# Written-out orders of the first and last tiles exchanged, transposed queries kept in four buffers, first two fetches of ScalarE swapped

## The chip, the cores and the metric

The kernel runs on one NeuronCore of a Trainium2 chip. The metric is device microseconds (us) of that core for one execution. The kernel before takes 268.44 us, the median of three runs (268.39 to 268.46).

## What is computed

One transformer block with adaptive layer norm, on x of shape 4 x 512 x 256 in f32. Cut to what matters:

```python
mod = (silu(c) @ wmod).reshape(4, 6, 1, 256)
sa, ca, ga, sb, cb, gb = (mod[:, i] for i in range(6))
ga, gb = sign(ga) * maximum(abs(ga), 0.25), sign(gb) * maximum(abs(gb), 0.25)
h = layernorm(x) * (1 + ca) + sa
q, k, v = split(h @ Wqkv)
q, k = rope(rmsnorm(q, q_norm_w)), rope(rmsnorm(k, k_norm_w))       # 16 heads of 16
scores = q @ k.T / 4, causal, at most 127 keys back
x = x + ga * (softmax(scores) @ v) @ Wo
h = layernorm(x) * (1 + cb) + sb
gate = argmax(h @ Wg.T); p = softmax(h @ Wg.T)[gate]                # 8 experts
x = x + gb * 4 * p * (h @ A[gate].T) @ Bw[gate].T                   # rank 64
```

## The kernel before

The 2048 rows are 16 tiles t of 128 rows, four to a batch element. Every tile goes through the same steps. TensorE (PE) transposes, projects and multiplies; VectorE (DVE) takes statistics, masks and maxima out of PSUM, adds residuals and picks the expert; ScalarE (ACT) copies PSUM to SBUF, takes squares and exponentials; GpSimd (POOL) takes inverse roots, applies the rope tables, masks the exponentials and folds the gates into the weights. Each engine has its own list of steps, written out by hand, and works it off strictly in order; semaphores tie the lists together. The order of the work is nothing but these four lists. For tiles 4 to 11 the lists of PE and the others are loops over s; the first tiles and the last ones are written out step by step.

The steps of a tile, with the lines that the profile gives: `x_stats` L952, `x_mean` L958, `x_variance` L1397 and `x_deviation` L1400 (POOL), `x_normed` L963; `x_T` (L273, as every transposition) and `hidden` L665 make hT. `queries_keys` and `values` on PE are L278, as all projections. Then ACT takes `squares` L680, POOL `mean_squares` and `inverse_rms` (L1397, L1400), ACT `queries_keys` L688, POOL `straight` L1434 and `crossed` L1444, DVE `rotated` L977; PE `rotated_T`, ACT `queries_T` L716 and `keys_T` L708. `score_group(t, n)` L346 multiplies the half n of the heads into the PSUM banks 0 to 3, which both halves share: the next group may write only when DVE has subtracted the maxima of the last one. DVE follows with `merge` L988, `maximum` L994 and two `subtract` L1000; PE with `scores_T`, ACT with `exps` L723, POOL with `own` L1457 and `previous` L1451; PE with `heads` (L367, L368), and so on through `heads_back`, `heads_T`, `project_heads`, `residual` L1019, `x1_stats` L1024, `x1_mean` L1030, `x1_variance`, `x1_deviation`, `x1_normed` L1035, `x1_T`, `hidden_moe`, `up`, the choice of the expert (L1045 to L1062), `chosen` L1079, `hidden_T`, `project_down` L428 and `result` L1087.

At the front stand steps that run once. `modulation_rows(which, bank)` L285 multiplies silu(c) with wmod; ACT copies the rows out (L645), `modulation_T` transposes them and `modulation` L653 makes the scales and shifts for every `hidden`. `gate_rows` and `gate_values` make the gates, SP stores them and fetches them back spread over the partitions, and `fold_first` (L1463, L1464, POOL) multiplies them into the output weights; `project_heads(0)` waits for that. `rope_table(j)` (L1095, L1098, DVE) makes the rope table of the j-th tile of a batch element, six instructions each. `fills` (POOL, L1391 to L1394) writes constants. `keep_busy(n, bank)` L436 is n matmuls of ones into a bank that nobody reads; each f32 matmul is two instructions in the profile. ACT's queue fetches x of tile 0 and then the first half of the contraction rows of wmod; SP's queue fetches c, the second half of those rows, and the rest.

## Time and profile before

| | us |
|---|---|
| median of three runs | 268.44 (268.39 to 268.46) |
| the profiled execution | 270.25 |
| its span, first to last instruction | 268.5 |
| TensorE busy | 255.7 (95%) |
| VectorE busy | 214.7 (80%) |
| GpSimd busy | 169.9 (63%) |
| ScalarE busy | 143.8 (54%) |

The profiled execution is 1.8 us longer than the median of the plain runs, and 1.75 us of it lie outside its span. Busy TensorE time includes `keep_busy`. The four lists of work can be followed in the trace by time: each row gives its start, how long the group took, the engine, the line, the tiles and, in brackets, how long the engine was idle before it and what released it.

### The profile page before, as it was taken

What the parts mean: (1) busy time and instruction counts of PE and PEld (TensorE: products, weight loads), DVE (VectorE), ACT (ScalarE), POOL (GpSimd) and SP (SyncE); (2) the same over time, 40 slices, a digit from 0 to 9 for tenths busy, and PEclk for the clock granted to TensorE, in tenths of its full rate; (3) what the DMA queues carried; (4) which work ended last, traced back from release to release, by engine and by line L of the source; (5) the groups of instructions that cost most, each with busy time, mean ns of one, the idle gap of its engine ahead of it and who ended that gap; (6) DMA issues with size and microseconds to landing.
All of it is one profiled execution on the core that took longest, in us unless ns stands there. A gap on an engine that the chain in (4) does not pass through costs nothing. (4 is left out here: it accounts for less than half of the span.)

```text
span 268.5 us, 8390 instructions
## 1 busy us (share of the span) xinstructions
PE 255.7 (95%) x3002; PEld 195.7 (73%) x3002; DVE 214.7 (80%) x439; ACT 143.8 (54%) x394; POOL 169.9 (63%) x298
## 2 busy tenths in 40 slices
PE   7989888999999999999999999999999999997995
PEld 6777565778777777878777777778787777775783
DVE  4478889998988897978889888979898979787432
ACT  2344744555556656565665665564655664633321
POOL 3053999969685567787794668676974576634210
PEclk9999999999999999999999999999999999999999
DMA  6995000000000000000000000000000000000000
GB/s 208 338 361 174 4 2 2 2 0 22 0 22 5 22 0 23 2 20 4 4 22 0 22 4 21 4 22 0 22 4 20 2 22 5 0 23 2 20 22 20
DMA packets 7256, 9.87 MB, mean 37 GB/s; under 512 B 672, under 2 KB 5936, under 8 KB 7088
## 3 DMA queue, kind: packets, MB, share of 16 engines
q1 hardware_dynamic: 6928, 8.94, 10.1%
q8 instruction: 25, 0.41, 0.7%
q10 hardware_dynamic: 288, 0.39, 0.4%
q14 instruction: 15, 0.12, 0.2%
HBM read 7.23 MB, written 2.11 MB: 35 GB/s over the span
## 5 line engine op out<-in xcount | busy, mean ns | idle before, releaser
L1457 POOL TENSOR_SCALAR_AFFINE_SELECT own_p<-expT 128x512 f32<-128x512 f32 x64 | 41.8, 662 | 19.4 <-ACT expT L723 19.4
L723 ACT ACTIVATE expT<-ps 128x512 f32<-128x512 f32 x64 | 37.0, 596 | 24.3 <-PE ps L273 23.5
L1451 POOL TENSOR_SCALAR_AFFINE_SELECT prev_p<-expT 128x512 f32<-128x512 f32 x48 | 32.0, 675 | 26.1 <-ACT expT L723 26.0
L278 PE MATMUL ps<-wqkv_s,hT 128*128 128x512 f32 (+1 forms) x128 | 47.2, 492 | 0.0
L1000 DVE TENSOR_TENSOR shifted<-ps,negm 128x512 f32<-128x512 f32 x64 | 43.1, 684 | 0.4
L273 PE MATMUL ps<-ident,shifted 128*128 128x128 f32 x256 | 39.1, 277 | 2.4 <-DVE x L1019 1.2
L994 DVE TENSOR_REDUCE negm<-ps 128x8 f32<-128x1024 f32 x32 | 39.1, 1222 | 2.5 <-issue 0.4
L273 PEld LDWEIGHTS ps<-ident,shifted 128*128 128x128 f32 x256 | 29.2, 141 | 9.9 <-issue 5.6
L278 PE MATMUL ps<-up_s,h2T 128*128 128x256 f32 (+2 forms) x132 | 35.9, 396 | 0.1
L988 DVE COPY_PREDICATED ps<-take_prev,ps 128x1024 f32<-128x1024 uint8 x24 | 29.4, 1225 | 8.1 <-PE ps L346 8.0
L428 PE MATMUL ps<-down_g,hmT 128*128 128x256 f32 x128 | 30.5, 381 | 0.2 <-ACT hmT L759 0.2
L428 PEld LDWEIGHTS ps<-down_g,hmT 128*128 128x128 f32 x128 | 23.8, 190 | 8.1 <-issue 5.3
L278 PEld LDWEIGHTS ps<-wqkv_s,hT 128*128 128x128 f32 x128 | 22.2, 192 | 10.1 <-issue 9.1
L346 PE MATMUL ps<-kT,qT 32*64 32x192 f32 (+4 forms) x960 | 27.8, 319 | 0.6 <-ACT kT L708 0.6
L278 PEld LDWEIGHTS ps<-up_s,h2T 128*128 128x128 f32 x132 | 22.3, 189 | 7.5 <-issue 2.9
L368 PE MATMUL ps<-own_p,v_s 128*17 128x128 f32 x512 | 24.9, 273 | 0.0
L1444 POOL TENSOR_TENSOR t<-qk,sinw 128x256 f32<-128x256 f32 x30 | 22.3, 764 | 1.1 <-ACT qk L688 1.1
L346 PEld LDWEIGHTS ps<-kT,qT 32*64 32x64 f32 (+1 forms) x960 | 17.7, 134 | 6.3 <-issue 5.3
L665 ACT ACTIVATE h2T<-ps,mod_s 128x128 f32<-128x128 f32 x32 | 12.9, 454 | 15.9 <-PE ps L273 15.9
L1434 POOL TENSOR_TENSOR t<-qk,cosw 128x512 f32<-128x512 f32 x16 | 20.7, 1291 | 0.9 <-ACT qk L688 0.7
L367 PE MATMUL ps<-prev_p,v_s 128*17 128x128 f32 x384 | 20.8, 275 | 0.4 <-issue 0.3
L1400 POOL TENSOR_TENSOR rs<-ve,pow_s 128x1 f32<-128x1 f32 x32 | 17.7, 552 | 4.6 <-POOL ve L1397 0.4
(90 smaller groups left out, 446.8 us busy)
## 6 DMA issues: line engine op xcount, KB each, us to landing
out<-obuf SPq DMA_DIRECT2D x16, 128.0 KB, 1.7
xs<-x SPq DMA_DIRECT2D x3, 512.0 KB, 9.2
wmod_s<-wmod SPq DMA_DIRECT2D x1, 1024.0 KB, 9.8
gates<-gate_rows SPq DMA_DIRECT2D x1, 1024.0 KB, 4.8
up_s<-up_t SPq DMA_DIRECT2D x1, 528.0 KB, 9.0
wqkv_s<-wqkv SPq DMA_DIRECT2D x1, 512.0 KB, 5.2
down_s<-down SPq DMA_DIRECT2D x1, 512.0 KB, 9.9
xs<-x SPq DMA_DIRECT2D x1, 384.0 KB, 7.8
```

Source lines behind the costliest of these rows:

```text
L273: last = pe.transpose(dst[:, i * P:(i + 1) * P], src, ident[:, :])
L278: last = pe.matmul(dst, lhs_t(k), rhs(k), start=(k == 0), stop=(k == parts - 1))
L346: last = pe.matmul(dst, qT[rows, t % 2, n, queries], flat[:, keys], start=True, stop=True)
L368: last = pe.matmul(dst, v_s[:, t % JT, h, :], own_p[:, c, i, :], start=(t % JT == 0), stop=True)
L428: last = pe.matmul(ps[:, B_DN, 0:D], hmT[:, t % 2, k, :], down_g[:, (t // JT) % 2, k, :], start=(k == 0), stop=(k == EC - 1))
L723: act.activation(expT[:, c, :, :].rearrange("p h q -> p (h q)"), ps[:, B_T[c], :], ACT.Exp).then_inc(a_exp[c], 1)
L988: dve.copy_predicated(own, pick, other).then_inc(v_pick[n], 1)
L994: dve.tensor_reduce(negm[:, n, :, :], own, AX.X, ALU.max, negate=True).then_inc(v_max[n], 1)
L1000: dve.tensor_tensor(shifted[:, t % 2, c, :, :], own[:, :, cc, :], negm[:, n, :, cc].unsqueeze(2).to_broadcast([P, CH, P]), ALU.add).then_i ...
L1444: pool.tensor_tensor(dst[:, :, a, :], src[:, :, 1 - a, :], sin[:, :, a, :], ALU.mult).then_inc(g_t2, 1)
L1451: pool.affine_select(out=prev_p[:, c, :, :], in_=expT[:, c, :, :], compare_op=ALU.is_ge, fill=0.0, base=-1, pattern=[[0, CH], [-1, P]], ch ...
L1457: pool.affine_select(out=own_p[:, c, :, :], in_=expT[:, c, :, :], compare_op=ALU.is_ge, fill=0.0, base=0, pattern=[[0, CH], [1, P]], chann ...
```

## The change

The steps themselves stay as they are, but for these:

- qT, the transposed queries, has four buffers instead of two, so `queries_T(t)` waits for the scores of tile t - 4 instead of t - 2.
- ACT's queue fetches wmod first and x of tile 0 second.
- `modulation_rows(0)` writes to bank 0 and `modulation_T(0)` to bank 5, both bank 7 before; `modulation_T(1)` bank 7, bank 4 before.
- The first `keep_busy` has 10 matmuls for 8, the two after it 4 and 10 for 5 and 12; the three of 3, 3 and 2 between the scores of tile 0 are gone.

All else is the order of the steps on each engine for tiles 0 to 3 and 12 to 15. The loops over s are as before. The core of the diff:

```diff
-WARM = 8
+WARM = 10
+QDEEP = 4
-        qT = sb("qT", [P, 2, GROUPS, P])
+        qT = sb("qT", [P, QDEEP, GROUPS, P])
@@ TensorE
-            modulation_rows(0, 7)
-            modulation_T(0, 7, (m_shift_s[0], 0))
+            modulation_rows(0, 0)
+            modulation_T(0, 5)
             x_T(0)
-            keep_busy(5, 3)
+            keep_busy(4, 3)
             queries_keys(0)
             values(0, (a_hT, 0))
-            keep_busy(12, 3)
+            keep_busy(10, 3)
+            x_T(1, (a_v, 0))
             gate_rows(1)
-            x_T(1, (a_v, 0))
             keep_busy(2, 3)
-            rotated_T(0)
+            rotated_T(0, (m_cols_s[0], 0))
             keep_busy(6, 3)
-            score_group(0, 0, (m_rows_s, 0))
             queries_keys(1, (a_qk, 0))
-            modulation_rows(1, 7, (m_cols_s[0], 0))
+            score_group(0, 0, (m_shift_s[0], 0), (m_rows_s, 0))
+            modulation_rows(1, 7)
             values(1, (a_hT, 1))
-            keep_busy(3, 5, (a_k, 0), (a_q, 0))
+            x_T(2, (a_v, 1))
+            scores_T(0, 0, (a_qk, 1))
+            modulation_T(1, 7, (m_shift_s[1], 0))
             score_group(0, 1)
-            x_T(2, (a_v, 1))
-            keep_busy(3, 5)
-            scores_T(0, 0, (a_qk, 1))
-            keep_busy(2, 5)
-            modulation_T(1, 4, (a_hT, 2))
             scores_T(0, 1, (a_k, 0), (a_q, 0))
             queries_keys(2, (a_exp[0], 0))
...
+            project_heads(0, (a_onT, 0))
             queries_keys(3, (a_exp[0], 1))
-            heads_T(0, (a_hT, 3))
             rotated_T(2, (a_exp[1], 1))
-            project_heads(0, (a_onT, 0))
             scores_T(1, 2, (v_x1, 0))
             scores_T(1, 3, (v_on, 0))
+            x1_T(0, (a_k, 2), (a_q, 2))
             score_group(2, 0)
             values(3, (a_exp[2], 1))
-            x1_T(0, (a_k, 2), (a_q, 2))
+            up(0, 0, (a_h2T, 0))
             heads(1, 0, (a_exp[3], 1))
...
@@ TensorE, last tiles
+            scores_T(14, 0, (v_hm, 12))
+            scores_T(14, 1, (v_hm, 12), (a_lsum, 12))
             heads_back(13, (a_oT, 13))
-            scores_T(14, 0, (v_hm, 12))
-            values(15, (a_exp[2], 13))
-            scores_T(14, 1, (v_hm, 12), (a_lsum, 12))
...
+            hidden_T(13, (v_on, 14))
             scores_T(15, 1, (v_hm, 13), (a_lsum, 13))
-            hidden_T(13, (v_on, 14))
@@ ScalarE
-                done(act, p_s[0], t - 2)
-                done(act, p_s[1], t - 2)
+                done(act, p_s[0], t - QDEEP)
+                done(act, p_s[1], t - QDEEP)
...
+            act.dma_start(wmod_s[:, 0, 0:2 * D], wmod[0:P, 0:2 * D]).then_inc(ld_mod, 16)
             act.dma_start(xs[:, 0, 0, :], x_t[0]).then_inc(ld_x[0], 16)
-            act.dma_start(wmod_s[:, 0, 0:2 * D], wmod[0:P, 0:2 * D]).then_inc(ld_mod, 16)
...
@@ VectorE
-            residual(0)
-            x1_stats(0)
-            x1_mean(0)
+            x1_mean(0)
+            subtract(1, 2)
+            subtract(1, 3)
+            x1_normed(0)
             rope_table(3)
-            x1_normed(0)
+            x_normed(4)
             merge(2, 0)
...
             maximum_logit(13)
+            count_down(13)
             denominators(14)
-            count_down(13)
+            choose(13)
             normalised(14)
-            choose(13)
+            one_hot(13)
             merge(15, 1)
-            one_hot(13)
             chosen(13)
@@ GpSimd
             x_variance(0)
+            fills()
             x_deviation(0)
-            fills()
...
+            fold_first()
             crossed(2)
             straight(2)
-            fold_first()
...
             own(1, 0)
             x1_variance(0)
+            x_variance(4)
             x1_deviation(0)
+            mean_squares(3)
+            x_deviation(4)
+            own(1, 1)
+            own(1, 2)
+            previous(1, 2)
             previous(1, 3)
             own(1, 3)
-            previous(1, 2)
-            own(1, 2)
-            mean_squares(3)
             inverse_rms(3)
```

ACT's list for the last tiles also takes `sums(13)` ahead of `heads_T(14)`, which stood behind it.

## Rows read from the trace of the kernel before

**Rows 1.** The page: the span.

```profile
span 268.5 us, 8390 instructions
```

**Rows 2.** Waits of TensorE, 60 to 226 us: us in total, times, longest.

```profile
PE ps L367 <- issue: 0.3, 2, 0.2
```

**Rows 3.** Waits of TensorE, 0 to 50 us.

```profile
PE ps L273 <- DVE xn L1035: 0.6, 1, 0.6
```

**Rows 4.** Waits of TensorE, 222 to 268 us.

```profile
PE ps L273 <- DVE hm L1079: 1.3, 2, 1.1
```

**Rows 5.** Timeline of TensorE, 0 to 20 us: start, us, engine, line, work.

```profile
1.16 3.78 PE L436 MATMUL ps<-ones_f 128*128 128x128 f32 x16 [1.16 <-POOL ones_f L1480]
5.57 1.10 PE L285 MATMUL ps<-wmod_s,silu 128*32 128x128 f32 x16 [0.63 <-DMA wmod_s<-wmod]
7.17 0.45 PE L273 MATMUL ps<-ident,mrows 128*128 128x128 f32 x1 [0.50 <-ACT mrows L645]
7.84 2.34 PE L436 MATMUL ps<-ones_f 128*128 128x128 f32 x10
9.97 3.07 PE L278 MATMUL ps<-wqkv_s,hT 128*128 128x512 f32 x8
18.46 1.50 PE L436 MATMUL ps<-ones_f 128*128 128x128 f32 x12
```

**Rows 6.** Timeline of ScalarE, VectorE and GpSimd, 0 to 20 us.

```profile
3.84 0.42 DVE L952 BATCH_NORM_STATS2 st<-xs 128x6 f32<-128x256 f32 x1
...
5.42 0.68 DVE L963 TENSOR_SCALAR xn<-xs,mv,rs 128x256 f32<-128x256 f32 x1 [0.94 <-POOL rs L1400]
5.47 0.33 POOL L1393 MEMSET first_s<- 128x1 f32 x8
...
8.15 0.81 ACT L665 ACTIVATE hT<-ps,mod_s 128x128 f32<-128x128 f32 x2
...
12.22 0.38 ACT L680 ACTIVATE sq<-ps 128x256 f32<-128x256 f32 x1 [3.26 <-PE ps L278]
```

**Rows 7.** DMA issues, 0 to 9 us: size and us from issue to landing.

```profile
wmod_s<-wmod ACTq DMA_DIRECT2D x1, 256.0 KB, 3.4
wmod_s<-wmod SPq DMA_DIRECT2D x1, 256.0 KB, 4.0
...
xs<-x ACTq DMA_DIRECT2D x1, 128.0 KB, 2.2
```

**Rows 8.** DMA queues, 4 to 4.5 us: packets, MB, share of 16 engines.

```profile
q1 hardware_dynamic: 50, 0.08, 42.0%
```

**Rows 9.** Timeline of TensorE, 20 to 45 us.

```profile
20.55 1.98 PE L278 MATMUL ps<-wqkv_s,hT 128*128 128x512 f32 x4
```

**Rows 10.** Timeline of VectorE, 20 to 45 us.

```profile
20.79 1.23 DVE L988 COPY_PREDICATED ps<-take_prev,neg_s 128x1024 f32<-128x1024 uint8 x1 [0.47 <-PE ps L346]
...
44.10 0.18 DVE L1030 BATCH_NORM_AGGREGATE mv<-st 128x2 f32<-128x6 f32 x1
```

**Rows 11.** Timeline of VectorE and TensorE, 44 to 78 us.

```profile
46.57 0.72 DVE L1035 TENSOR_SCALAR xn<-x,mv,rs 128x256 f32<-128x256 f32 x1
...
47.34 0.44 PE L273 MATMUL ps<-ident,xn 128*128 128x128 f32 x2 [0.63 <-DVE xn L1035]
```

**Rows 12.** Timeline of GpSimd, 20 to 45 us: first and last-but-one of the fold.

```profile
36.99 0.72 POOL L1463 TENSOR_TENSOR wo_g<-wo_s,gates 128x256 f32<-128x256 f32 x1
...
39.50 2.10 POOL L1464 TENSOR_TENSOR down_g<-down_s,gates 128x256 f32<-128x256 f32 x3
```

**Rows 13.** The page, costliest groups: mean ns of one behind the busy time.

```profile
L1457 POOL TENSOR_SCALAR_AFFINE_SELECT own_p<-expT 128x512 f32<-128x512 f32 x64 | 41.8, 662 | 19.4 <-ACT expT L723 19.4
```

**Rows 14.** Timeline of TensorE and VectorE, 222 us to the end.

```profile
240.86 1.03 PE L278 MATMUL ps<-up_s,h2T 128*128 128x256 f32 x4
...
241.89 0.23 DVE L1062 TENSOR_SCALAR onehot<-score,best 128x8 f32<-128x8 f32 x1
242.21 0.69 DVE L1079 TENSOR_TENSOR hm<-ps,onehot 128x512 f32<-128x512 f32 x1
```

More of the change, by code:

```diff
@@ L504, in _ @@
             score_group(3, 0)
-            x1_T(1, (a_k, 3), (a_q, 3))
             scores_T(2, 3, (v_out, 0))
             values(4, (a_exp[2], 2))
+            x1_T(1, (a_k, 3), (a_q, 3))
+            heads(2, 0, (a_exp[3], 2))
             up(1, 0, (a_h2T, 1))
-            heads(2, 0, (a_exp[3], 2))
+            x_T(5, (a_v, 4))
             heads(2, 1)
             up(1, 1, (a_qk, 4))
-            x_T(5, (a_v, 4))
             heads_back(2, (a_oT, 2))
@@ L586, in _ @@
             score_group(14, 0)
+            values(15, (a_exp[2], 13))
             scores_T(13, 3, (v_out, 11))
@@ L771, in _ @@
             queries_keys(0)
+            hidden(1)
             gate_rows(1)
[L773 removed]
             queries_T(0)
@@ L777, in _ @@
             values(1)
+            queries_keys(1)
             modulation_rows(1, 7)
-            queries_keys(1)
             hidden(2)
+            modulation(1, 7)
             exps(0, 0)
-            modulation(1, 4)
             exps(0, 1)
@@ L788, in _ @@
             exps(0, 3)
+            values(2)
             queries_keys(2)
             out_T(0)
-            values(2)
             hidden(3)
+            heads_T(0)
             exps(1, 0)
             exps(1, 1)
-            heads_T(0)
-            queries_T(2)
             squares(3)
             keys_T(2)
+            queries_T(2)
             exps(1, 2)
@@ L808, in _ @@
             exps(2, 0)
+            exps(2, 1)
             heads_T(1)
-            exps(2, 1)
             chosen_T(0)
             squares(4)
+            queries_T(3)
             keys_T(3)
-            queries_T(3)
             exps(2, 2)
+            exps(2, 3)
             hidden_moe(1)
-            exps(2, 3)
+            values(4)
             queries_keys(4)
+            hidden(5)
             negative_maximum(1)
-            values(4)
+            out_T(2)
             sums(1)
-            out_T(2)
-            hidden(5)
+            exps(3, 0)
             heads_T(2)
-            exps(3, 0)
             exps(3, 1)
@@ L1135, in _ @@
             x_stats(2)
+            x_stats(3)
             x_mean(2)
-            x_stats(3)
+            x_normed(1)
             crossed_first()
-            x_normed(1)
+            x_mean(3)
             rotated(0)
-            x_mean(3)
             gate_values()
+            x_normed(2)
             rope_table(1)
@@ L1189, in _ @@
             merge(2, 1)
-            x_mean(6)
+            rotated(3)
+            x_mean(5)
+            probability(0)
             maximum(2, 1)
-            rotated(3)
             subtract(2, 2)
             residual(1)
+            subtract(2, 3)
+            x_stats(6)
             x1_stats(1)
             x1_mean(1)
-            probability(0)
-            subtract(2, 3)
+            result(0)
+            x_stats(7)
+            x_normed(5)
             x1_normed(1)
-            result(0)
+            x_mean(6)
             merge(3, 0)
-            x_normed(5)
             maximum(3, 0)
-            x_stats(7)
             maximum_logit(1)
@@ L1207, in _ @@
             choose(1)
+            subtract(3, 0)
             subtract(3, 1)
             one_hot(1)
-            subtract(3, 0)
             chosen(1)
             denominators(2)
+            x_mean(7)
             normalised(2)
+            rotated(4)
             merge(3, 1)
-            rotated(4)
             maximum(3, 1)
+            probability(1)
+            subtract(3, 2)
             residual(2)
+            x1_stats(2)
+            x1_mean(2)
             subtract(3, 3)
-            x1_stats(2)
-            probability(1)
-            x1_mean(2)
-            subtract(3, 2)
+            result(1)
             x1_normed(2)
-            result(1)
+            merge(4, 0)
             x_normed(6)
-            merge(4, 0)
-            x_mean(7)
             maximum(4, 0)
@@ L1615, in _ @@
             own(12, 3)
+            crossed(14)
             straight(14)
-            crossed(14)
-            own(13, 1)
-            previous(13, 1)
-            own(13, 0)
             previous(13, 0)
@@ L1624, in _ @@
             mean_squares(15)
+            own(13, 1)
             inverse_rms(15)
-            previous(13, 2)
+            previous(13, 1)
+            own(13, 0)
             own(13, 2)
             previous(13, 3)
+            previous(13, 2)
             own(13, 3)
```

157 lines of the change are left out of this document (75 added, 82 removed).

## The prediction

> **What bounds the kernel now.** I read the page, then TensorE's waits over three stretches, then the timelines of the four engines side by side at the front and at the end. The span is 268.5 us [rows 1] in an execution of 270.25 us, so 1.75 us lie around it; the median of the plain runs is 268.44. All edits act inside the span, so I take a change of the span off the median as it stands. From 60 to 226 us TensorE waits for 0.3 us in all [rows 2]: the middle is a gapless queue of TensorE work, its lists are unchanged, and it hands on whatever lead or delay it is given. Four buffers for qT act there on a wait that costs nothing, as ScalarE's queries_T(t) asks for scores of tile t - 2 that TensorE has long computed; I cost them at nothing here (they only let the front be reordered). So the time is decided before 60 us and after 220 us, by gaps and fillers of TensorE and by its clock in the first 10 us.
>
> **Part 1: up to the squares of tile 0.** Before, TensorE runs 16 filler instructions in 3.78 us from 1.16, that is 0.236 each, waits 0.63 us for wmod, works 1.10 us, waits 0.50 us for the copied rows, then goes on without a gap. The ten fillers at 7.84 still take 0.234 each, those at 18.46 take 1.50 / 12 = 0.125 [rows 5]. The profile grants full clock everywhere, but the first pace is that of 1.2 GHz and the second that of 2.4. The first projection starts at 9.97; its four 512-column instructions at the pace of a later one (1.98 us for four, [rows 9], less 0.25 of overlap, so 1.73) would end at 11.70 and be read by ScalarE 0.3 later; the squares start at 12.22 [rows 6], so about the first half microsecond of it still ran slow and the clock rose near 10.4. That is 3.2 us after the last pause, at 7.17.
>
> After the change the first filler is 20 instructions: 20 x 0.236 = 4.72, to 5.88. It covers the pause at 5.57 and starts the modulation rows 0.31 later; behind it TensorE has run unbroken from 1.16 to 5.88 + 1.10 = 7.0, 5.8 us where the earlier unbroken stretch was 3.8. If a longer unbroken stretch raises the clock, it is up by about 7.5. Then: rows copied and transposed 0.31 later than before, hT of tile 0 from 8.15 + 0.31 = 8.46 to 9.27 [rows 6]; four fillers at full clock are over before that (8.1 + 8 x 0.125 = 9.1), so the projection starts at 9.37, ends 1.73 + 0.3 later and the squares start at 11.4: 12.22 - 11.4 = 0.8 us earlier. If the clock rises as before, at 10.4, the fillers end at 8.15 + 8 x 0.234 = 10.02 and the projection starts 0.16 us earlier than the fillers let it before (7.84 + 2.34 = 10.18): a gain of 0.1 at most. The price of a clock that comes still later is 1.73 us for the projection alone, as it would run at half speed. I take 0.8, the unbroken stretch being what differs, and keep 0 and -1.7 as ends.
>
> The Trainium skill (TensorE: Matmul & The Clock Gate, Part 1: The HAM clock gate) says that one kernel can show different numbers of slow matmuls at its start from run to run, so one trace need not fix the moment; the three runs within 0.07 us speak for a moment that is the same in each.
>
> The swapped fetches: x of tile 0 lands 2.2 us after its issue at 0.8, wmod's two halves 3.4 and 4.0 us after theirs at 1.2 [rows 7]. TensorE waits for both halves, and SP's, the later, isn't moved; while both are under way SP's queue has 42% of the engines [rows 8]. So the swap brings wmod nothing (bounds: 0, and 0.3 that the longer filler would hide anyway), and x then lands when the queue's last byte did, 1.2 + 3.4 = 4.6, for 3.0 before. Its statistics start at 4.8 for 3.84 [rows 6]. GpSimd's fills now stand ahead of x_deviation(0) with some 0.6 us (the eight memsets alone 0.33), but xn comes at 5.42 + 0.96 + 0.6 = 7.0 and takes 0.4 to 0.7, and x_T(0) stands behind the transposed modulation, at 7.41 + 0.31 = 7.7. It is hidden with 0 to 0.3 us left; without that cover it costs what x is later.
>
> The Trainium skill (Trainium Kernel Development and Optimization, Key Constraints) has it that fetches issued from several engines share the same 16 DMA engines. By that an earlier issue on one queue takes from the other, and the row of SP's 42% agrees.
>
> From the squares to the scores of tile 0 there is one chain (POOL's root, the qk copy, rope, transposition, copies), and nothing in it is removed. x_normed(1) goes ahead of crossed_first and x_mean(3) ahead of rotated(0), where x_normed(1) was; the same DVE work is on the chain within 0.1 us. I take 0.
>
> **Part 2: 19.9 us to the gapless stretch.** First a loss. queries_keys(1) now stands before score_group(0, 0), and the six fillers before both stay. Scores that started at 19.89 start at 20.0 + 1.7 = 21.65, so merge(0, 0), at 20.79 before [rows 10], starts at 22.5: VectorE loses 1.7 us and has done x_normed(2), 0.4, meanwhile. TensorE itself loses nothing: it did that projection right behind anyway, at 20.55 [rows 9], and where it then had 16 filler instructions (keep_busy 3, 3 and 2: 16 x 0.125 = 2.0 us) it now has gaps of about that size. I followed the lists with the durations of the timelines: scores_T(0, 0) at 25.9 for 26.5, score_group(1, 0) at 32.3 for 32.5, heads_back(0) at 36.3 for 36.5. So the front of the part is a lead of 0.2 us for TensorE, with VectorE's loss eaten.
>
> Then fold_first, 41.60 - 36.99 = 4.6 us of GpSimd [rows 12], goes ahead of crossed(2) and straight(2). It starts some 3 us earlier, at 33.8, and ends at 38.4, so project_heads(0) can go before queries_keys(3); rotated(2) slips from 37.6 to 42.0, and rotated_T(2) from 41.3 to 42.7. TensorE waits 0.6 us there and reaches score_group(2, 0) at 44.9, 0.15 late.
>
> What pays is the next wait. Before, x1_mean(0) ends at 44.28 [rows 10], but rope_table(3) stands in front of x1_normed(0), which comes at 46.57, and TensorE, with nothing else in its list, starts x1_T(0) at 47.34 after a wait of 0.63 [rows 3, 11]. Now x1_normed(0) stands ahead of the table: x1_mean(0) 42.7, the root 44.0, xn2 44.5, x1_T(0) 44.65, ahead of score_group(2, 0). So score_group(2, 0), values(3), up(0, 0) and both heads of tile 1 run without that wait, and the lead is 1.4 us at the end of heads(1, 1). A new wait takes 0.5 of it back: inverse_rms(3) now stands behind four more masks of GpSimd (own and previous of tile 1, 0.66 each, [rows 13], of which two or three are in its way), so the qk copy of tile 3 ends at 49.9 and up(0, 1) waits for it. score_group(2, 1) starts at 51.6 for 52.5, 0.9 us early, and I find no wait from there to tile 3. Bounds: the wait of 0.63 alone, with its drain 0.8, if all else cancels; 1.4 if the new wait vanishes; -1.2 if VectorE's late merges (1.7 - 0.4, less 0.1) are not eaten. I take 0.9.
>
> **Part 3: the last tiles.** TensorE's waits after 222 us are 1.3 us for hm [rows 4] and shorter ones. Following the lists, heads_T(13) now waits 1.3 us for the maxima of group (14, 1) ahead of it on VectorE, but VectorE's subtractions for tile 14 are 0.6 earlier and project_down(12) starts at 232.8 for 232.7: nothing won. The long wait for hm of tile 13: chosen(13) is held from 241.89 by one_hot, now moved ahead of merge(15, 1), and starts at 242.21; up(13, 1), which it reads, runs to 241.89 [rows 14], 0.1 before chosen could start. So 0.2 us can be had of the 0.32, and sums(13) earlier only removes a rival for it. The last list steps, from heads_back(15) on, are unchanged. I take 0.15; bounds -0.3 and 0.3.
>
> Sum: 0.8 + 0 + 0.9 + 0.15 = 1.85. The profiled execution would be 270.25 - 1.85 = 268.4 with a span of 266.65, and the median 268.44 - 1.85 = **266.6 us**.
>
> **The rivals.** (a) The clock rises when it did. For it: the trace shows one rise and not its cause. Then 0.1 + 0.9 + 0.15 = 1.15, so 267.3. (b) Slower: VectorE's chain becomes the bound at merge(0, 0). Place: the projection in front of the first scores; price 1.7 - 0.4 = 1.3 us, and GpSimd's fold ahead of rope(2) keeps it from being recovered. It decides if DVE's subtractions of tiles 0 and 1 end so late that TensorE reaches score_group(2, 0) later than at 46.3 instead of 44.9, the 1.4 us that the x1 step gives. For it: VectorE is 80% busy over the span, by the page; against: before, the fillers stood exactly where TensorE could afford to wait. At the clock of (a): 268.44 - 0.1 + 1.2 - 0.15 = 269.4. (c) The lead of part 2 is used up by waits that I missed, with the clock of (a): 0.1 + 0 to 0.3, so 268.2. (d) The clock rises later since TensorE now pauses at 7.0 to 7.47, later than before: +1.7 - 0.9 - 0.15, so 269.1. (e) x of tile 0 bounds the front: if it lands at 5.2, hT is 0.6 late and part 1 gives 0.2: 267.2, which falls in with (a).
>
> **How the numbers follow.** Forecast 0.42, (a) with (e) 0.30, (c) 0.13, (b) 0.11, (d) 0.04. What a measurement here can tell from no change is 0.2%, 0.54 us, so below 267.9 is faster and above 269.0 slower. The forecast and (a) are faster; of (c) nearly all is the same; (b) and (d) are slower, with a little of each beside its bound: faster 0.71, same 0.15, slower 0.14. The likeliest case alone reaches from 265.9 (1.4 in part 2, 0.9 in part 1) to 267.2; with (a) and (c) the range is 265.8 to 268.5, which leaves out (b) and (d) and a little below.
>
> **What would show it.** Right: in the timeline of TensorE the fillers behind x_T(0) at 0.12 us each and the squares of tile 0 before 11.6; x1_T(0) ahead of 45 (less the lead of part 1) with no wait above 0.3 for L1035; a new wait of up(0, 1) for the qk copy; hm wait near the end 0.2 shorter. Wrong: slow fillers until 10 us (then a); a wait of TensorE for shifted or for kT over 1.5 us between 28 and 38 us (then b); waits over 1 us in all between 52 and 70 us, where I expect none (then c); x_T(0) waiting for xn (then e).

## The result and the profile after

The changed kernel takes **272.8 us** (272.59 to 273.15, four runs) where the kernel before takes 268.45 in the same comparison: a ratio of 1.015, 95% interval 1.0128 to 1.0171. I had forecast 266.6. The profiled execution of after took 272.86. Its page, of the span and of each engine's busy time:

```profile
span 271.1 us, 8352 instructions
...
PE 254.6 (94%) x2984; PEld 192.5 (71%) x2984; DVE 217.0 (80%) x439; ACT 143.4 (53%) x394; POOL 169.5 (63%) x298
```

TensorE is busy 254.6 us, 253.9 in a second profile of the kernel before (below), so most of the 4.3 us are waits. VectorE runs the same 439 instructions for 217.0 us that took 214.6 in that profile: the same work, and 2.4 us more. The waits of TensorE, 30 to 62 us (us in total, times, longest), first in that second profile of before, then in after:

```profile
PE ps L273 <- ACT oT L729: 0.9, 1, 0.9
PE ps L346 <- ACT kT L708: 0.7, 1, 0.7
PE ps L273 <- DVE xn L1035: 0.6, 1, 0.6
PE ps L273 <- DVE x L1019: 0.6, 1, 0.6
```

```profile
PE ps L275 <- DVE shifted L999: 1.5, 2, 1.2
PE ps L280 <- ACT qk L687: 1.2, 1, 1.2
PE ps L275 <- DVE rr L976: 0.5, 1, 0.5
PE ps L275 <- ACT oT L728: 0.5, 1, 0.5
PE ps L275 <- DVE hm L1078: 0.3, 1, 0.3
```

The wait of 0.6 for the second xn is gone, as forecast. In its place stand 1.5 for the shifted scores and 1.2 for the qk copy; all waits of this stretch together are 4.0 for 2.8. The same view, 222 us to the end, against [rows 4]:

```profile
PE ps L275 <- DVE hm L1078: 1.2, 2, 1.0
PE ps L275 <- DVE on L1012: 1.1, 2, 0.9
```

The wait for hm is 0.1 shorter, and the one for `on`, the normalised heads, is 1.1 where it was 0.2.

**The kernel before has two courses.** I profiled it a second time. Its TensorE and ScalarE at the front, against [rows 5] and [rows 6]:

```profile
7.13 1.28 PE L436 MATMUL ps<-ones_f 128*128 128x128 f32 x10
8.56 2.82 PE L278 MATMUL ps<-wqkv_s,hT 128*128 128x512 f32 x8
...
10.55 0.38 ACT L680 ACTIVATE sq<-ps 128x256 f32<-128x256 f32 x1 [2.14 <-PE ps L278]
```

The ten fillers take 0.13 us each, not 0.23, and the squares of tile 0 start at 10.55, not 12.22. The span is 266.9. The granted clock is 1.0 throughout in both profiles; that the clock came later in the first is read off the pace of the same fillers. Of 102 plain runs of the kernel before over six chips, 75 took 268.2 to 269.6 us and 27 took 270.0 to 270.6. The profile I predicted from (270.25) belonged to the rarer course; the median belongs to the other. All that follows compares with the second profile.

**Where the time went.** Seven instants of TensorE and ScalarE cut each profile into stretches. The forecast column is my own working (with the clock gain in the first row); us:

| stretch | before | forecast | after |
|---|---|---|---|
| start to the squares of tile 0 | 10.55 | 11.4 | 11.04 |
| to score_group(1, 0) | 20.24 | 20.1 | 21.24 |
| to score_group(2, 0) | 12.28 | 12.6 | 13.52 |
| to score_group(2, 1) | 7.78 | 6.7 | 7.65 |
| to project_down(0) | 5.44 | 5.45 | 5.77 |
| to project_down(2) | 29.45 | 29.45 | 29.89 |
| to project_down(11) | 130.11 | 130.1 | 130.17 |
| to the end of the span | 51.02 | 50.9 | 51.86 |

In the trace that I predicted from, every stretch but the first is within 0.02 us of the column "before"; the first is 12.22. These stretches repeat to some 0.1 us from one execution to the next, which is what let single profiles tell the experiments apart below. One thing crosses a cut: x1_T(0), 0.34 us in after, stands ahead of score_group(2, 0) there and behind it before, so that 0.34 of the third row's loss is work that the fourth row no longer has.

### The profile page after: what moved, and what is told of

Same layout as the page of the kernel before. It is cut to its first block, busy times and chain, and to the rows that moved or that the text cites. A ratio compares the mean times of both kernels' runs of the same rounds, so it can differ in the third digit from the quotient of the medians.

```text
span 271.1 us, 8352 instructions
## 1 busy us (share of the span) xinstructions
PE 254.6 (94%) x2984; PEld 192.5 (71%) x2984; DVE 217.0 (80%) x439; ACT 143.4 (53%) x394; POOL 169.5 (63%) x298
## 4 chain that ended last, share of the span: by engine, by line
PE 74%; DVE 14%; issue 4%; POOL 4%; ACT 3%; DVEq 0%; ACTq 0%; POOLq 0%
PE ps L280 27%; PE ps L275 20%; PE ps L430 10%; PE ps L348 7%; PE ps L370 4%; PE ps L369 4%; DVE negm L993 3%; DVE ps L987 3%; PE ps L438 2%; DVE sinw L1097 2%; DVE shifted L999 1%; POOL t L1443 1%; DVE hm L1078 1%; DVE rr L976 1%; DVE cosw L1094 1%
## 5 line engine op out<-in xcount | busy, mean ns | idle before, releaser
L1450 POOL TENSOR_SCALAR_AFFINE_SELECT prev_p<-expT 128x512 f32<-128x512 f32 x48 | 32.6, 688 | 32.0 <-ACT expT L722 31.9
L1456 POOL TENSOR_SCALAR_AFFINE_SELECT own_p<-expT 128x512 f32<-128x512 f32 x64 | 41.7, 660 | 12.6 <-ACT expT L722 12.6
L1396 POOL TENSOR_TENSOR ve<-mv,eps_ln 128x1 f32<-128x1 f32 x32 | 6.4, 200 | 25.6 <-DVE mv L1029 19.0
```

The source lines that it names most:

```text
L1450: pool.affine_select(out=prev_p[:, c, :, :], in_=expT[:, c, :, :], compare_op=ALU.is_ge, fill=0.0, base=-1, pattern=[[0, CH], [-1, P]], ch ...
L1456: pool.affine_select(out=own_p[:, c, :, :], in_=expT[:, c, :, :], compare_op=ALU.is_ge, fill=0.0, base=0, pattern=[[0, CH], [1, P]], chann ...
```

## The experiments

**The kernel before, once more.** No edit; it gives the base of the table.

> The kernel before, once more. Its profiled execution took 270.25 us where its plain runs took 268.44; the changed kernel's profiled execution and its plain runs agree at 272.8. If the 1.8 us belong to the profile of this kernel, the profiled execution is again near 270.3 and the plain runs near 268.4. Rival: the kernel has two courses of its front (the clock rising earlier or later), and the profiled execution showed the slower one; then a second profile may show a span near 266.7, and the squares of tile 0 near 10.5 to 11.5 us for 12.2.

268.79 (268.48 to 270.27, ten runs), with both courses in them.

**The front alone and the end alone.** One kernel has the front of after and the last tiles of before, the other the reverse with the four qT buffers.

> The changed order of tiles 0 to 3, the fillers, the fetches and the four buffers of qT, with the last tiles ordered as before. Theory: front and end act apart, since the loop between them hands on what it is given (project_down starts 1.7 us later than before on tiles 2 to 11 in the changed kernel, and another 0.9 later on the last ones). Then this one keeps the 1.7 and loses the 0.9: about 271.9 plain. Rival: the late end is caused by the late front (another alignment of the engines on entering the last tiles); then the end costs 0 here or 0.9 still, or the result differs from 271.9 by over 0.5.

> The changed order of tiles 12 to 15 and four buffers of qT, with the front as before. Theory of two separate losses: plus 0.9, so 269.3. Rival, that the end's order is only bad behind the changed front: 268.4 within 0.3.

The front alone: 272.43, ratio 1.0127 (1.0086 to 1.0168); two of its four executions had a mean granted clock of 0.993 or 0.994, and the two at 1.0 took 271.68 and 272.06. The end alone: 269.72, 1.0039 (1.0016 to 1.0062). In the profiles the front alone has the stretches of after (21.24, 13.50, 7.66, 5.77, 29.89) and then 51.03; the end alone has those of before and then 51.86. So the two are independent: the front costs some 3.4 us and the end 0.8. The deeper qT shows nothing: 130.18 against 130.11 over the loop. The profile of the front alone also caught a late start, TensorE and ScalarE:

```profile
7.89 0.61 PE L275 MATMUL ps<-ident,xn 128*128 128x128 f32 x2 [0.94 <-DVE xn L962]
8.29 1.92 PE L438 MATMUL ps<-ones_f 128*128 128x128 f32 x8
...
12.63 0.38 ACT L679 ACTIVATE sq<-ps 128x256 f32<-128x256 f32 x1 [3.29 <-PE ps L280]
```

Here x of tile 0, second in its queue, landed 4.2 us after its issue, TensorE paused 0.94 us for xn, and the fillers behind ran at 0.24 each. The granted clock, 1.0 up to 8 us, was 0.50 from 8 to 10 and 0.64 from 10 to 12.

**The two edits of the first microseconds.** Before with the longer first filler; after with the fetches in the order of before; before with the fetches swapped.

```diff
-WARM = 8
+WARM = 10
```

> The kernel before with ten matmuls in the first filler for eight, nothing else. In the profile of the changed kernel the fillers behind x_T(0) run at 0.12 us each for 0.234 and the squares of tile 0 start at 11.0 for 12.2. Theory: the longer unbroken first stretch raises the clock earlier; then the same here, squares 0.5 to 1 us earlier than in the profile of before, and the plain time 0.5 to 1 us lower. Rival: the moment of the rise isn't tied to the filler and differs from run to run; then the plain time stays at 268.4 within 0.2.

```diff
+            act.dma_start(xs[:, 0, 0, :], x_t[0]).then_inc(ld_x[0], 16)
             act.dma_start(wmod_s[:, 0, 0:2 * D], wmod[0:P, 0:2 * D]).then_inc(ld_mod, 16)
-            act.dma_start(xs[:, 0, 0, :], x_t[0]).then_inc(ld_x[0], 16)
```

> The changed kernel with ScalarE's two fetches in the order of before. In the profile of the front alone x of tile 0 landed 4.2 us after its issue, xn ended at 7.8 and TensorE waited 0.9 for it, after which the fillers ran at 0.24 us each. Theory: x of tile 0 on the path costs the front 0.5 to 2 us by delay and clock; then xn of tile 0 by 6.5, the squares of tile 0 by 10.6 and a plain time of 272.2 or less for 272.8, and less spread. Rival: the fetch is hidden and the whole loss is in the order behind it; then 272.8 within 0.3.

> The kernel before with ScalarE's two fetches swapped and nothing else. Theory: x of tile 0 lands at 4.7 to 5.4 for 3.1, hT of tile 0 comes 0.3 to 1 us later and the time is 0.3 to 1.5 us above before. Rival, the swap hidden behind the modulation: 268.7 within 0.2.

Longer filler: 269.16 (268.34 to 269.48, ten runs), 1.0002 (0.9982 to 1.0022), squares at 10.60. It gives the median nothing, as the early clock was there already: the kernel before had 268.68 in the same comparison, 0.5 less, with three of its 25 runs in the later course, which none of these ten took. After with x first: 272.58, 1.0104 (1.0074 to 1.0135), squares at 10.45 instead of 11.04. Before with the swap: 269.1, 1.0012 (0.9978 to 1.0045), squares at 10.87 instead of 10.55. Over the profiles of all kernels here, leaving the late starts out, the squares start at 10.23 to 10.97 with x first (eight profiles, mean 10.5) and at 10.71 to 11.28 with it second (nine, mean 11.0). The two groups overlap, and the plain times of the two direct pairs are within their noise; by the profiles the swap costs 0.3 and 0.6 us in those pairs and 0.4 in the mean, where I had it hidden.

**The scores of tile 0.** My slower rival was that VectorE's late merge(0, 0), behind queries_keys(1), sets the pace. Two kernels put the scores back in front, the second both halves of them:

```diff
@@ the first; the second also moves score_group(0, 1) ahead of x_T(2)
+            score_group(0, 0, (m_shift_s[0], 0), (m_rows_s, 0))
             queries_keys(1, (a_qk, 0))
-            score_group(0, 0, (m_shift_s[0], 0), (m_rows_s, 0))
```

> The changed kernel with score_group(0, 0) ahead of queries_keys(1) again. In the changed kernel VectorE waits 1.9 us for those scores. Theory: this delay isn't eaten, as my prediction had it, but runs through VectorE's chain to the gapless stretch; then merge(0, 0) starts 1.7 earlier and the plain time is 1 to 1.7 below 272.8. Rival (the prediction's): TensorE's later waits swallow it, 272.8 within 0.3.

> The changed kernel with score_group(0, 0) ahead of queries_keys(1), and score_group(0, 1) ahead of x_T(2), as they stood before the change. Moving the first alone changed nothing, as the second still waited behind scores_T(0, 0). Theory: with both, score_group(0, 1) starts near 23 for 25.3 and maximum(0, 1) and the subtractions behind it 0.5 to 1 us earlier, so score_group(1, 0) comes by 31.6 for 32.3 and the plain time falls by 0.4 to 1. Rival: the chain through the rope of tile 1 on GpSimd sets score_group(1, 0), and the time stays within 0.3.

272.91 and 273.01 (1.0130 and 1.0152): nothing. In the second, merge(0, 0) starts at 19.55 instead of 21.29, and score_group(1, 0) at 32.17 in both, 0.1 from after. The lead is spent at one place, VectorE of that kernel:

```profile
24.59 2.10 DVE L987 COPY_PREDICATED ps<-take_prev,neg_s 128x1024 f32<-128x1024 uint8 x1
28.04 1.04 DVE L976 TENSOR_TENSOR rr<-t 128x512 f32<-128x512 f32 x1 [1.36 <-POOL t L1443]
```

VectorE comes earlier to rotated(1) and waits longer there for GpSimd's rope product, 1.36 for 0.68.

**rotated(1) behind maximum(0, 1).** In after rotated(1) stands ahead of the maximum. VectorE and GpSimd of after, against [rows 10]:

```profile
25.61 2.44 POOL L1443 TENSOR_TENSOR t<-qk,sinw 128x256 f32<-128x256 f32 x2
...
28.15 1.03 DVE L976 TENSOR_TENSOR rr<-t 128x512 f32<-128x512 f32 x1 [0.68 <-POOL t L1443]
29.10 1.21 DVE L993 TENSOR_REDUCE negm<-ps 128x8 f32<-128x1024 f32 x1
30.35 1.29 DVE L999 TENSOR_TENSOR shifted<-ps,negm 128x512 f32<-128x512 f32 x2
...
32.63 1.36 DVE L1097 TENSOR_TENSOR sinw<-normw,trig_s 128x128 f32<-128x128 f32 x2
```

```diff
             merge(0, 1)
-            rotated(1)
             maximum(0, 1)
+            rotated(1)
```

> The changed kernel with VectorE's rotated(1) behind maximum(0, 1), as before the change. In the changed kernel maximum(0, 1) stands behind rotated(1), which waits 0.7 us for GpSimd's crossed(1). Theory: this serial chain (rope of tile 1, maximum, two subtractions) is why score_group(1, 0) comes at 32.3 though the scores of tile 0 were free to come 1.7 earlier; with it undone the subtractions end 1 us earlier, score_group(1, 0), which also needs the turned tile 1, comes 0.3 to 0.7 earlier, and the plain time falls by 0.2 to 0.7. Rival: rotated_T(1) then comes that much later and score_group(1, 0) doesn't move.

271.29 (271.14 to 271.86), 1.0083 (1.0052 to 1.0113): 1.5 us below after, the largest single step; 1.4 of it lie in the two stretches below. Its VectorE:

```profile
27.28 1.22 DVE L993 TENSOR_REDUCE negm<-ps 128x8 f32<-128x1024 f32 x1
28.42 0.68 DVE L976 TENSOR_TENSOR rr<-t 128x512 f32<-128x512 f32 x1
29.02 1.28 DVE L999 TENSOR_TENSOR shifted<-ps,negm 128x512 f32<-128x512 f32 x2
...
31.29 0.49 DVE L1097 TENSOR_TENSOR sinw<-normw,trig_s 128x128 f32<-128x128 f32 x2
```

The maximum fills the time in which the product isn't ready, and the subtractions end 1.3 us earlier. A second gain comes with it: rope_table(2), now over before the masks of GpSimd start, takes 1.6 us from 30.22, and 2.4 in after. The two stretches shrink from 21.24 to 20.26 and from 13.52 to 13.10.

**The table and the qk copy.** In after rope_table(3) stands from 45.12 to 48.85, beside five masks of GpSimd; it took 2.45 us before, where two of its six instructions met masks. VectorE and GpSimd of after, with the first four masks:

```profile
45.12 0.41 DVE L1094 TENSOR_TENSOR cosw<-normw,trig_s 128x256 f32<-128x256 f32 x1
45.46 1.35 DVE L1097 TENSOR_TENSOR sinw<-normw,trig_s 128x128 f32<-128x128 f32 x2
46.73 0.85 DVE L1094 TENSOR_TENSOR cosw<-normw,trig_s 128x256 f32<-128x256 f32 x1
47.50 1.35 DVE L1097 TENSOR_TENSOR sinw<-normw,trig_s 128x128 f32<-128x128 f32 x2
...
45.38 1.28 POOL L1456 TENSOR_SCALAR_AFFINE_SELECT own_p<-expT 128x512 f32<-128x512 f32 x2
46.62 1.45 POOL L1450 TENSOR_SCALAR_AFFINE_SELECT prev_p<-expT 128x512 f32<-128x512 f32 x2
```

A pair of the 128x128 products takes 0.48 with GpSimd idle and 1.35 here. Taken one by one, each of the four products starts within a mask and ends 0.14 us behind that mask's end; the second and the last of them, with their masks:

```profile
45.98 0.68 POOL L1456 TENSOR_SCALAR_AFFINE_SELECT own_p<-expT 128x512 f32<-128x512 f32 x1
46.09 0.71 DVE L1097 TENSOR_TENSOR sinw<-normw,trig_s 128x128 f32<-128x128 f32 x1
...
48.03 0.68 POOL L1456 TENSOR_SCALAR_AFFINE_SELECT own_p<-expT 128x512 f32<-128x512 f32 x1
48.14 0.71 DVE L1097 TENSOR_TENSOR sinw<-normw,trig_s 128x128 f32<-128x128 f32 x1
```

Behind the table stand merge(2, 0) at 49.10 and the maximum of tile 0's logits, whose negative ScalarE has in its list ahead of the qk copy. TensorE of after:

```profile
51.77 1.10 PE L280 MATMUL ps<-up_s,h2T 128*128 128x256 f32 x4 [1.21 <-ACT qk L687]
```

The first test takes that link out of ScalarE's list:

```diff
-            negative_maximum(0)
             values(3)
             queries_keys(3)
+            negative_maximum(0)
```

> The changed kernel with ScalarE's negative_maximum(0) behind values(3) and queries_keys(3). In the changed kernel it stands ahead of them and waits for VectorE's logit maximum, which stands behind rope_table(3) (3.7 us long) and merge(2, 0); the qk copy of tile 3 then ends at 51.6 and up(0, 1) waits 1.2 us. Theory: without that the wait of up(0, 1) falls to 0.3 or less and the plain time by 0.7 to 1.2. Rival: POOL's inverse root or VectorE's score_group chain is right behind it, and the time falls by under 0.3.

272.94, 1.0123 (1.0081 to 1.0164): no gain in the plain time, 0.34 in the stretches (7.50 and 5.58). The wait for qk is gone and the next one is right behind it, TensorE:

```profile
50.31 1.10 PE L280 MATMUL ps<-up_s,h2T 128*128 128x256 f32 x4
...
53.09 0.91 PE L348 MATMUL ps<-kT,qT 32*64 32x192 f32 x32 [1.01 <-DVE shifted L999]
```

So ScalarE's order was the smaller part of the cause; VectorE was late for both. The second test builds each table one place earlier:

```diff
             rope_table(1)
+            rope_table(2)
             merge(0, 0)
...
-            rope_table(2)
+            rope_table(3)
             merge(1, 0)
...
             x1_normed(0)
-            rope_table(3)
```

> The changed kernel with VectorE's rope_table(2) right behind rope_table(1), where VectorE waits 1.9 us for the first scores and GpSimd is idle, and rope_table(3) where rope_table(2) was. In the changed kernel rope_table(3) takes 3.7 us beside GpSimd's masks (2.45 before), and merge(2, 0) and the logit maximum of tile 0 come only behind it. Theory: that table is what delays tile 2, so merge(2, 0) starts at 46.6 or earlier for 49.1, TensorE's wait for the qk copy goes, and the plain time is 1.5 to 2.2 us below the changed kernel's. Rival: the loss sits ahead of tile 2 (the rope of tiles 1 and 2) and the time falls by under 0.7.

271.83 (271.39 to 273.04), 1.0108 (1.0063 to 1.0154), 1.0 us below after, though its profile and one more of its four runs had the late start of the front alone. Against that one project_down(2) is 1.5 us earlier, 89.15 for 90.69. Both waits are gone: the stretch to score_group(2, 1) is 6.40 instead of 7.65, and the next 5.45 instead of 5.77. The first of them is 1.38 us below before. Of this 0.34 is x1_T(0) itself, moved ahead of the cut, and 1.0 is gain: what I had forecast of the early x1_T(0), with the table out of VectorE's way.

**GpSimd's fold.** The fold stands ahead of rope(2) in after. The opposite, with project_heads(0) behind rotated_T(2) on TensorE and rotated(2) ahead of denominators(0) on VectorE to suit:

```diff
-            fold_first()
             crossed(2)
             straight(2)
+            fold_first()
```

> The changed kernel with GpSimd's fold_first (4.15 us) behind crossed(2) and straight(2), VectorE's rotated(2) ahead of denominators(0), and TensorE's project_heads(0) behind rotated_T(2), as before the change. Theory A: the early fold delays the rope of tile 2 by over 4 us and costs the 0.5 us wait for rotated(2) and what hangs on it, so the time falls by 0.4 to 1. Theory B: rope_table(3) behind it is what decides, so taking this away changes under 0.3.

276.21 (275.42 to 277.48, three runs; a fourth, with a mean granted clock of 0.974, took 280.53), 1.0288 (1.0222 to 1.0353): slower than after by 3.4 us, score_group(2, 0) at 48.30 for 45.80, with 1.3 us of TensorE waiting for the normalised heads and 3.3 for shifted. Taking the three moves back together thus costs more than it gives, and the early fold is not what loses the time in this order; the wait of 0.5 for rotated(2) that comes with it, and that I had forecast, stays in after and in the mended front below.

**All of the front mended, and the kernel before with its tables early.** The first is after with x fetched first, the tables early, rotated(1) late and the last tiles of before.

> The changed front with three pieces undone or moved (x of tile 0 fetched first, rope_table(2) and (3) one place earlier each, rotated(1) behind maximum(0, 1)) and the last tiles ordered as before. If the pieces add up (0.6 for the fetch, 1.5 for the tables, 0.9 for the end, 0.2 to 0.7 for rotated), 272.8 comes down to 269.1 to 269.6, and the part from score_group(2, 0) to project_down(2) is 0.8 us shorter than in the kernel before, the gain that my prediction had named for x1_T(0). Rival: the pieces share one slack and the sum falls short; then over 270.2.

```diff
@@ the kernel before
             rope_table(1)
+            rope_table(2)
             merge(0, 0)
...
-            rope_table(2)
+            rope_table(3)
             merge(1, 0)
```

> The kernel before with rope_table(2) right behind rope_table(1), rope_table(3) where rope_table(2) was, and nothing else. x1_normed(0) then waits for GpSimd's root alone and x1_T(0) comes up to 0.5 us earlier; merge(0, 0) comes 1.1 us later, as the second table has only 0.5 us of idle VectorE there. Theory (the order of tables decides over the gain at x1_T(0) in both kernels): the plain time falls by 0.3 to 0.6. Rival: the late merge(0, 0) runs through VectorE's chain, and the time rises by 0.3 to 1.

268.71 (268.18 to 269.36, twelve runs), 0.9983 (0.9963 to 1.0002), and 268.68 (268.31 to 270.43, twelve runs), 0.9985 (0.9965 to 1.0005). In the first the stretches are 20.25, 13.09, 6.41, 5.44 and 29.89. Its median lies below the 269.1 to 269.6 that I had added up. VectorE of it, where after has rope_table(3):

```profile
43.30 0.41 DVE L1034 TENSOR_SCALAR xn<-x,mv,rs 128x256 f32<-128x256 f32 x1
44.03 0.64 DVE L962 TENSOR_SCALAR xn<-xs,mv,rs 128x256 f32<-128x256 f32 x1 [0.32 <-POOL rs L1399]
45.32 1.23 DVE L987 COPY_PREDICATED ps<-take_prev,ps 128x1024 f32<-128x1024 uint8 x1 [0.65 <-PE ps L348]
```

Counted with x1_T(0) in one and the same stretch, the x1 step gains 1.03, and 0.47 (12.28 to 12.75) with 0.44 (29.45 to 29.89) eat it: 0.1 is left. Of the 0.47 no single wait tells the cause; it stays open. In the second, the tables cost 0.39 ahead of score_group(1, 0) and give back 0.52. No version is shown to beat the kernel before: both intervals hold 1.

**The 0.44** between project_down(0) and project_down(2) is in every kernel with the front of after. 0.39 of it lie between score_group(3, 0) and score_group(3, 1), and no wait stands there (the only one above 0.1 is 0.2, and before has one of 0.2). What differs in the timeline is that up(1, 0) and x_T(5) stand between the two halves of the heads of tile 2, which ran in one row before. In after the last heads before up start at 64.65 and up at 65.04, where heads follow one another in 0.22; the heads behind x_T(5) start 0.31 after it. Two more such changes of work, at 0.1 to 0.2 each, make 0.2 to 0.4. No kernel tried this alone, so it is read and not shown.

**The end.** heads_back(13) and heads_T(13) follow each other closely in after. TensorE of the kernel with the end alone:

```profile
226.87 0.63 PE L275 MATMUL ps<-ident,oT 128*128 128x128 f32 x4
228.44 0.44 PE L275 MATMUL ps<-ident,on 128*128 128x128 f32 x2 [0.95 <-DVE on L1015]
...
231.90 1.97 PE L430 MATMUL ps<-down_g,hmT 128*128 128x256 f32 x8
```

Before, it waits 0.21 at that place, and project_down(12) starts at 231.04. The first kernel takes heads_back(13) forward again and lets VectorE serve it sooner; the second also gives ScalarE's values(15) its turn ahead of out_T(13).

```diff
-            score_group(14, 1)
             heads(13, 1)
+            score_group(14, 1)
+            heads_back(13, (a_oT, 13))
             scores_T(14, 0, (v_hm, 12))
             scores_T(14, 1, (v_hm, 12), (a_lsum, 12))
-            heads_back(13, (a_oT, 13))
...
-            merge(14, 1)
-            maximum(14, 1)
             denominators(13)
+            merge(14, 1)
             normalised(13)
+            maximum(14, 1)
@@ ScalarE, the second kernel
+            values(15)
             out_T(13)
             exps(14, 1)
-            values(15)
```

> The changed kernel with heads(13, 1) ahead of score_group(14, 1) and heads_back(13) ahead of scores_T(14, 0) on TensorE, and VectorE's denominators(13) and normalised(13) ahead of maximum(14, 1), as before the change. In the changed kernel heads_T(13) waits 0.95 us for these. Theory: this spot is the 0.5 to 0.8 us that the end loses; then project_down(13) to project_down(15) keep the distance of tile 11 within 0.2 and the plain time falls by 0.6 to 0.9. Rival (the prediction's account): VectorE's subtractions, then 0.6 later, take the 0.95 back, and the time stays within 0.2.

> As e10_heads_first, with ScalarE's values(15) ahead of out_T(13). In e10 the wait of 0.95 us for the normalised heads went, but heads_T(13) then waited 1.1 us for that copy, as it needs the bank that the copy reads. Theory: with both undone project_down(12) to (15) keep the distance of tile 11 within 0.3 us, where the changed kernel adds 0.8 to 0.9. Rival: the loss moves on to the next wait and project_down(13) is still 0.6 or more behind.

274.49, 1.0196 (1.0152 to 1.0241), and 274.66, 1.0193 (1.0155 to 1.0231): slower than after. Some 1.1 us of it are the clock at the front, which fell in three of the four runs of each (last section); the last stretch is 52.38 and 52.37, 0.5 above after. The waits of TensorE from 222 us in the first, where that for `on` is down to 0.2:

```profile
PE ps L275 <- ACT v_s L696: 1.1, 1, 1.1
PE ps L275 <- DVE rr L976: 0.4, 1, 0.4
```

In the second v_s is gone and `on` is back at 1.2, with 0.5 for rr. Each repair hands the same microsecond to the next in line. That the end's order costs 0.8 is shown; which of its moves does it stays open.

**Both score groups early, in the mended front.** With rotated(1) late the scores of tile 0 might pay after all, so the first kernel takes both score groups forward as above. The second adds to it:

```diff
             values(1, (a_hT, 1))
+            keep_busy(6, 5, (a_k, 0), (a_q, 0))
             score_group(0, 1)
```

> As e13_combined, with score_group(0, 0) ahead of queries_keys(1) and score_group(0, 1) ahead of x_T(2), as in the kernel before. Alone on the changed kernel this gave nothing, as maximum(0, 1) stood behind rotated(1) and so behind GpSimd's rope. With that undone maximum(0, 1) follows its scores at once. Theory: score_group(0, 1) at 23.5 for 25.2, rotated(1) and the subtractions 0.5 us earlier, and the plain time 0.3 to 0.6 below e13, which is below the kernel before. Rival: rotated(1) is held by GpSimd's crossed(1), which ends at 27.8 either way, and the time stays within 0.2 of e13.

> As e16_combined_pair, with keep_busy(6) into bank 5 between values(1) and score_group(0, 1), where TensorE waited 1.8 us in e16 and every group behind it then ran slow (four transpositions in 1.06 us for 0.66). Theory: the missing fillers let the clock fall, and that, not the order, made e16 slower than e13; then the groups behind are at 0.6 to 0.66 again, score_group(1, 0) comes by 30.9 for 31.9, the granted clock is 1.0 in nearly all runs and the plain time is 0.5 to 1.2 below e16's 269.55. Rival: the order itself costs it (xn of tile 3 took 1.2 us beside GpSimd), and the time stays above 269.2.

269.55 (269.07 to 270.11, twelve runs), 1.0027 (1.0011 to 1.0042), and 269.65 (268.67 to 270.26, twelve runs), 1.0011 (0.9987 to 1.0034). Without the fillers TensorE stands still for 1.80 us behind score_group(0, 0). The first kernel by stretches of 2 us (busy time of PE, PEld, DVE, ACT and POOL, then the granted clock, DMA share and GB/s), and its TensorE:

```profile
22.00:24.00 2.00, 0.32 (x2) 0.00 (x0) 1.97 (x4) 1.34 (x4) 1.50 (x4) 1.00 0.94 311
24.00:26.00 2.00, 1.88 (x21) 1.69 (x22) 2.00 (x3) 0.10 (x1) 2.00 (x3) 0.61 0.53 213
26.00:28.00 2.00, 1.79 (x9) 1.42 (x8) 1.97 (x3) 1.82 (x6) 1.56 (x2) 0.54 0.00 0
```

```profile
24.12 0.99 PE L348 MATMUL ps<-kT,qT 32*128 32x128 f32 x16 [1.80 <-DVE shifted L999]
...
25.52 1.06 PE L275 MATMUL ps<-ident,shifted 128*128 128x128 f32 x4
```

The granted clock falls to half, 2.4 to 1.2 GHz, and four transpositions take 1.06 us that take 0.60 in the kernel with the fillers. The mean clock was 0.992 to 0.994 in seven of the twelve runs without them and 0.997 or more in all twelve with them; the stretch to score_group(1, 0) is 21.49 and 20.72. The plain time did not follow. Of the first kernel's runs the five at 1.0 took 269.07 to 269.40 and the seven others 269.52 to 270.11, so the clock costs it some 0.5; but the early scores themselves cost as much, as the stretch is 20.25 in the mended front without them and 20.72 here. Also, the profile with fillers is level with the second of before up to project_down(11), but its last store landed 0.7 us later. Whether that comes with the kernel I can't tell.

## Why the prediction was wrong

**The base of the sum.** I took 1.85 off the median with terms read from an execution that was 1.8 us above that median. I named the gap at the start and put it down to what lies outside the span; but the plain runs have that overhead too. 1.67 of it was the later clock, 12.22 for 10.55. The Trainium skill (TensorE: Matmul & The Clock Gate, Part 1: The HAM clock gate), which I weighed, says that one kernel can differ from run to run there. I let three runs within 0.07 us speak against it, and the 27 slower of 102 bear it out. My working up to the squares was otherwise on the safe side: fillers at 0.13 each as forecast, squares at 11.04 for 11.4. But the early clock was there already in the runs of the median, so the gain of 0.8 in the sum was 0.

**The swapped fetches.** "Hidden with 0 to 0.3 us left" failed: it costs some 0.4, and in the late start 0.94 of waiting for xn. My rival (e), x bounding the front, was the right mechanism.

**19.9 to 45 us: the step that cost most.** "I followed the lists with the durations of the timelines" is where it broke. score_group(1, 0) came 1.0 late instead of 0.15 early, and score_group(2, 0) another 0.9 later than worked out. The term of part 2, 0.9 us gained by score_group(2, 1), became 2.1 lost. I did see the late merges, and rightly held that they are eaten: the two kernels with early scores gain nothing. What I missed is that rotated(1), ahead of the maximum, makes VectorE wait for a product that comes late: crossed(1) takes 2.44 us beside merge(0, 1), where crossed(2) takes 1.40. The product is no later than before, where crossed(1) took 2.49 and rotated(1) started 17.2 us behind the squares, as it does here with 17.1; but before the maximum and one subtraction were over by then. The maximum, which needs no one, waits with it, and everything behind is pushed beside the masks. Putting rotated(1) behind the maximum gives 1.4 of the 2.1 by which the two stretches exceed my working; the cause of the other 0.7 stays open. Rival (b) had the right place to look, TensorE waiting for shifted between 28 and 38 us, and about the right size, but the wrong cause; its threshold, score_group(2, 0) later than 46.3 in the time of the old trace, was passed: 45.80 plus the 1.2 us by which the squares of after are earlier is 47.0.

**The x1 step.** Right in mechanism: x1_T(0) follows the shifted scores without a wait of over 0.3, and the time from score_group(2, 0) to the end of heads(1, 1) shrinks by 1.4, 0.34 of it x1_T(0) itself, which now stands ahead. By my working it was 1.55 (from 0.15 late to 1.4 early), so the size was nearly right. The new wait for the qk copy came too, and there the size was off: 1.2 instead of 0.5, with 0.3 for hm behind it. I had it come from GpSimd's root behind masks. The runs show VectorE's table instead: 3.7 us beside the masks, where its six instructions take 1.6 alone. The prediction prices it nowhere.

In both places the neighbour sets the duration. The rows show it: 0.28 for a product alone and 0.71 beside masks of 0.65 to 0.81. The Trainium skill (SBUF — State Buffer, SBUF: two separate sides) says that a GpSimd operation that reads SBUF and a VectorE operation with two SBUF inputs share one pair of ports, and that whichever starts first has it for its whole instruction. The rows agree, as each product ends 0.14 us behind the mask that ran when it started.

**The middle.** "Hands on whatever lead it is given" held: 130.17 for 130.11. "No wait from there to tile 3" nearly held, with the 0.3 for hm that scores_T(2, 0) asks for, but 0.44 went without a wait, in a piece that I had costed by its list.

**The end.** I said -0.15 and it is +0.8. The 0.1 to 0.2 at hm is there. The step that failed is "nothing won" for heads_T(13): I had the wait, at 1.3 (measured 0.95), and held that VectorE's earlier subtractions pay for it, but project_down(12) came 0.6 late on the measure of the loop's end and project_down(13) 0.9.

The losses against before: 0.5 (first stretch) + 2.2 (to score_group(2, 0)) + 0.2 (to project_down(0)) + 0.5 (to project_down(11)) + 0.8 = 4.2, but for rounding the 4.3 between the spans. With the gain of 1.85 that I forecast and that did not come, this is the 6.2 by which I was off.

## What to carry to other kernels

Before terms are taken off a median, ask whether the profiled execution belongs to it: if it lies above all plain runs, find the stretch in which, and take no gain there. In a list worked through, a VectorE operation with two SBUF inputs that lands beside GpSimd's work costs up to the rest of that work's instruction on top (0.28 became 0.71 here), so move such operations to where GpSimd idles and never ahead of a reduction that could run meanwhile. Cutting two profiles at the same six or seven instants shows at once which stretch an edit changed, to a tenth of a microsecond, where plain runs need a full one; but look first for work that the edit has moved across a cut.

## What the runs showed of the hardware

- The start of the kernel before has two courses, 1.7 us apart, in about 3 of 4 and 1 of 4 runs. None of the 22 runs of the two kernels with x fetched first, ten matmuls in the first filler and no other loss at the start (before with the longer filler, and the combined one) took the late course by their times. The longer filler may thus remove the late course, though it lowers no median; 22 runs make that likely and don't show it.
- Pauses within dense work can halve the clock. In the last kernel for the end TensorE paused 0.90 and 1.21 us with 0.65 of work between them, and the clock fell (same columns as above); the eight transpositions took 1.93 us for 1.25 in after, which has the same two pauses at full clock:

```profile
30.00:32.00 2.00, 0.86 (x4) 0.86 (x5) 1.97 (x5) 1.09 (x3) 0.87 (x2) 0.81 0.00 0
32.00:34.00 2.00, 2.00 (x14) 1.54 (x16) 1.16 (x6) 1.19 (x2) 0.97 (x2) 0.50 0.00 0
```

- GpSimd is slowed as well: a 128x2 addition that starts within merge(0, 0) takes 1.08 us and ends 0.04 behind it, and 0.19 elsewhere.
